# Graph attention layer: weights of the first stage awaited one by one, item products among the projections, later weights and zeroed key buffers during the decode

## The chip, the core and the metric

The kernel runs on one core of a Trainium2 chip. The core has a matrix engine (TensorE, PE in the profile, with its weight loads as PEld), a vector engine (VectorE, DVE), a scalar engine (ScalarE, ACT), a general engine (GpSimd, POOL) and a queue engine (SyncE, SP) that issues transfers. ACT and POOL can issue transfers too. All transfers of the core run on 16 DMA engines. The metric is the device time of one execution in microseconds; less is better.

## The reference

One layer of a graph network over 4096 nodes with 512 features and 8 heads of 64. `adj` is a 4096 x 4096 matrix of 0 and 1.

```
q, k, v = x @ Wq.T + bq, x @ Wk.T + bk, x @ Wv.T + bv        # [4096, 8, 64] each
scores  = einsum('nhd,mhd->hnm', q, k) / 8
scores  = where(adj + eye == 0, -1e9, scores)
ctx     = softmax(scores) @ v
h1      = layer_norm(x + ctx @ Wo.T + bo)
out     = layer_norm(h1 + relu(h1 @ W1.T + b1) @ W2.T + b2)  # hidden width 2048
```

## The kernel before

There are three stages, each a block of its own: all engines meet between two of them.

**First stage**, `project_and_list` (lines 75 to 558). Two works run side by side. PE projects the 4096 rows in 8 groups of 512. A group is 12 chunks: 4 for q (line 277, 12 matmuls each) and 8 for k and v in turn (line 289). Every operand is split into a high part (a copy of ACT) and a low part (a difference of DVE for the weights and the first two groups of x, of POOL for the later groups, line 235), and each product is three matmuls. ACT takes the sums out of PSUM (two buffers for q, four for k and v) and issues the stores to `q_tab` (line 341) and `kv_tab` (line 357). ACT's wait for all weights and both biases is one semaphore (line 322); DVE's queue begins with the bias of k (line 379), which itself waits for ACT's copies of line 328; PE's queue begins with a wait for that bias (line 249).

Beside it the adjacency matrix is read once: 64 tiles of 1 MB through a ring of four buffers (line 186, SP), one DVE reduction each (line 396). Four stores of SP (line 191) put zeros into `cell_tab` out of the first q buffer; ACT waits for them (line 330) ahead of group 0's first eviction, since that writes this buffer. For every 8 tiles DVE counts the cells with a neighbour (`marks`), PE makes prefix sums of the counts at the chunks named in `SUMS` (line 175), DVE works out places from them (`starts`), and POOL scatters eight columns of cells to `cell_tab` (line 223). DVE then works out `past` (line 440) and the number of rounds. After its last group PE makes three products of ones and `past` (line 301), which DVE copies and turns into `it_tile` and `it_reset`, the tile and the reset of each of the items (lines 454 to 462). Only then does DVE come to the decode (line 467): SP has loaded the cells (lines 199 and 201), 90 chained DVE instructions turn them into records, and SP stores these (line 205). For this input one pass of the decode loop is enough.

**Second stage**, `attend` (lines 561 to 939). It works through 162 items of 64 queries by 256 gathered keys. For each POOL issues four gathers (line 706: two of adjacency rows, two of key and value rows), five items ahead; a key buffer (there are six) is filled again only after PE's `pv_done` for its last item. PE transposes the keys (line 754), makes scores (lines 770 and 776), transposes probabilities (787) and multiplies by the values (801). SP loads records and q tiles and stores results, in one queue. DVE zeroes the six key buffers at the start (line 868); rows whose index is out of bounds keep that zero. In SP's step 0 the queue also issues the third stage's weights and vectors, `early` (line 683): 1, 4 and 4 MB, then six broadcasts of 256 KB.

**Third stage**, `feed_forward` (from line 941), uses those weights; it is not changed.

## Time and profile before

| | us |
|---|---|
| three runs: median (lowest to highest) | 2181.76 (2181.22 to 2184.03) |
| the profiled execution | 2180.42 |
| its span | 2178.3 |
| PE busy | 1891.9 (87%) |
| DVE busy | 1270.9 (58%) |
| ACT busy | 943.3 (43%) |
| POOL busy | 764.0 (35%) |

The page's slices show the three stages. The first ends at about 383 us, the second at about 1290, the third is the rest. A busy time is the sum over the span; a timeline row gives the start and the duration of an instruction, and in brackets how long its engine sat idle before it and what ended that. For a transfer the row on a queue (SPq, ACTq) is its issue, not its landing.

### The profile page before, as it was taken

To read this page: it belongs to the slowest core of one execution; us is meant where nothing else is said; L and a number is where in the kernel's file an instruction comes from. 1 tells how busy PE (TensorE), PEld (TensorE's weight loads), DVE (VectorE), ACT (ScalarE), POOL (GpSimd) and SP (SyncE) were. 2 spreads that over 40 slices of the span, in tenths; PEclk is the share of its full clock that TensorE was granted. 3 is DMA by queue.
4 is the path that set the end of the run, shared out by engine and by line. 5 is a ranking of instruction groups with operands and counts; after the bars stand their busy time and mean duration, and the time that the engine had idled before them with its cause. 6 is when DMAs were issued, how large, how long until landed. Compare 5 with 4: busy or idle time off the path is not lost. (4 is left out here: it accounts for less than half of the span.)

```text
span 2178.3 us, 53434 instructions
## 1 busy us (share of the span) xinstructions
PE 1891.9 (87%) x17550; PEld 1575.5 (72%) x17550; DVE 1270.9 (58%) x2671; ACT 943.3 (43%) x2197; POOL 764.0 (35%) x757
## 2 busy tenths in 40 slices
PE   3999990458888888888888857999999999999997
PEld 3777770347676666667766646888888888888886
DVE  5767718446666666666666646544555554555553
...
GB/s 314 418 388 392 342 118 17 256 264 242 234 241 213 210 224 239 225 218 207 203 199 192 187 67 29 30 30 29 29 29 29 29 29 29 29 29 38 29 10 20
DMA packets 183406, 329.83 MB, mean 151 GB/s; under 512 B 58307, under 2 KB 117059, under 8 KB 174656
## 3 DMA queue, kind: packets, MB, share of 16 engines
...
## 5 line engine op out<-in xcount | busy, mean ns | idle before, releaser
L706 POOL DMA_INDIRECT att_adj<-in_adj_tab,att_rec x334 | 328.0, 982 | 185.0 <-issue 96.1
L706 POOL DMA_INDIRECT att_kv<-kv_tab,att_rec x334 | 338.4, 1013 | 131.6 <-issue 77.5
L754 PE MATMUL att_tr_ps<-att_ident,att_kv 128*128 128x128 f32 x1320 | 218.1, 289 | 180.4 <-DMA att_kv<-kv_tab,att_rec 104.6
L1107 PE MATMUL ff_hid_ps<-ff_hT,ff_high 128*128 128x256 f32 x2048 | 371.5, 283 | 1.7 <-DVE ff_hT L1256 1.7
L829 ACT ACTIVATE att_kT<-att_tr_ps 128x512 f32<-128x512 f32 x330 | 200.5, 608 | 370.1 <-PE att_tr_ps L754 356.4
L1107 PEld LDWEIGHTS ff_hid_ps<-ff_hT,ff_high 128*128 128x128 f32 x2048 | 321.5, 190 | 9.5 <-DVE ff_hT L1256 2.1
L1123 PE MATMUL ff_w_ps<-ff_high,ff_hid 128*128 128x512 f32 x1024 | 323.4, 397 | 0.0
L1185 ACT ACTIVATE it_tile<-ff_hid_ps,ff_b 128x256 f32<-128x256 f32 x256 | 107.4, 471 | 477.2 <-PE ff_hid_ps L1107 477.2
L905 DVE TENSOR_REDUCE att_gmax<-att_s_ps 128x4 f32<-128x1024 f32 x164 | 200.8, 1224 | 192.0 <-ACT att_s L842 110.7
L754 PEld LDWEIGHTS att_tr_ps<-att_ident,att_kv 128*128 128x128 f32 x1320 | 142.0, 143 | 214.2 <-issue 188.4
L1107 PE MATMUL ff_hid_ps<-ff_hT,rest_w1T 128*128 128x256 f32 x1024 | 288.9, 282 | 0.0
L842 ACT ACTIVATE att_s<-att_s_ps,att_negm 128x256 f32<-128x256 f32 x652 | 259.0, 508 | 0.0
L1304 DVE TENSOR_TENSOR ff_hid<-it_tile,ff_hid 128x512 fp32r<-128x512 f32 x128 | 88.6, 692 | 287.6 <-ACT ff_hid L1188 282.3
L1123 PEld LDWEIGHTS ff_w_ps<-ff_high,ff_hid 128*128 128x128 f32 x1024 | 184.7, 188 | 36.3
L801 PEld LDWEIGHTS att_o_ps<-att_kv,att_pT 128*64 128x64 f32 x5184 | 164.3, 138 | 62.7 <-issue 62.7
L1123 PE MATMUL ff_w_ps<-rest_w2T,ff_hid 128*128 128x512 f32 x512 | 202.5, 396 | 0.0
L1107 PEld LDWEIGHTS ff_hid_ps<-ff_hT,rest_w1T 128*128 128x128 f32 x1024 | 194.4, 190 | 0.0
L801 PE MATMUL att_o_ps<-att_kv,att_pT 128*64 128x65 f32 x5184 | 186.8, 225 | 0.0
L776 PE MATMUL att_s_ps<-att_kT,att_qT 64*64 64x256 f32 x2624 | 182.3, 394 | 0.0
L850 ACT ACTIVATE att_pT<-att_pT_ps 128x512 f32<-128x512 f32 x324 | 175.4, 598 | 1.2 <-PE att_pT_ps L787 1.0
L787 PE MATMUL att_pT_ps<-att_ident,att_s 128*128 128x128 f32 x1296 | 170.4, 275 | 0.0
L396 DVE TENSOR_REDUCE qkv_red<-qkv_adj 128x32 f32<-128x2048 int32 x64 | 144.6, 2283 | 43.6 <-DMA qkv_adj<-in_adj_tab 42.5
(199 smaller groups left out, 2729.9 us busy)
## 6 DMA issues: line engine op xcount, KB each, us to landing
qkv_adj<-in_adj_tab SPq DMA_DIRECT2D x64, 1024.0 KB, 10.4
...
ctx_rows<-att_orun SPq DMA_DIRECT2D x162, 130.0 KB
...
q_tab<-qkv_q ACTq DMA_DIRECT2D x8, 1024.0 KB, 28.0
...
```

Source lines behind the costliest of these rows:

```text
L396: dve.tensor_reduce(red[:, t // TQ % 2, t % TQ, :], adj[:, t % ADJ, :, :], AX.X, ALU.max, apply_absolute_value=True)\
L706: return pool.indirect_dma_start(out=out, out_offset=None, in_=src, in_offset=bass.IndirectOffsetOnAxis(ap=index.bitcast(U32), axis=0), ** ...
L754: mm = pe.transpose(tr_ps[:, n * P:(n + 1) * P], kv[it.b][:, c, at:at + P], ident[:, :])
L776: mm = pe.matmul(s_ps[to, r, j, u * KEYS:(u + 1) * KEYS], qT[it.b % R3][of, c, :], kT[r][of, c, :], start=False, stop=True, tile_position= ...
L787: mm = pe.transpose(pT_ps[:, j, n * P:(n + 1) * P], s[it.b % R2][:, m, c * P:(c + 1) * P], ident[:, :])
L801: mm = pe.matmul(values_of(j * HB + u)[to, :], pT[:, j, u * CK + c, to], kv[it.b][:, c, at:at + DK + 1], start=c == 0, stop=c == CK - 1, t ...
L829: act.activation(kT[it.b % R2][:, u * HB:(u + 1) * HB, :].rearrange("p c k -> p (c k)"), tr_ps[:, :], ACT.Copy)\
L842: ins = act.activation(s[it.b % R2][:, m, :], s_ps[:, it.b % R2, j, u * KEYS:(u + 1) * KEYS], ACT.Exp, bias=negm[it.b][:, m:m + 1], scale= ...
L850: act.activation(pT[:, j, :, :].rearrange("p c q -> p (c q)"), pT_ps[:, j, :], ACT.Copy).then_inc(pT_read, 1)
L905: dve.tensor_reduce(gmax[it.b][:, :], s_ps[:, it.b % R2, :, :].rearrange("p j (u k) -> p (j u) k", k=KEYS), AX.X, ALU.max)\
L1107: mm = pe.matmul(hid_ps[:, n % 2, j * RF:(j + 1) * RF], part(1, k)[:, i, f * P:(f + 1) * P], hT[l][:, i, :], start=(i, l, k) == todo[0], s ...
L1123: mm = pe.matmul(w2_ps[:, t, :], hid[l][:, n % RING, j * RF + t * P:j * RF + (t + 1) * P], part(2, k)[:, n * FB + j, :], start=start, stop ...
```

## The change

In the first stage the three weight matrices have a semaphore each, and ACT waits for each just ahead of its copy. The biases move to POOL's queue, at its head, and `bk` comes as two rows instead of a broadcast to 128. On DVE the bias of k and the low part of x's second group move behind the low parts of the weights and the first four reductions; PE waits for the bias ahead of its first k chunk. The prefix sums stand two chunks earlier (`SUMS`). The three item products stand at chunks 88, 89 and 92 of 96; ACT reads them into `it_f`, and the arithmetic for `it_reset` and `it_tile` is on POOL, behind its last scatter. There POOL also zeroes the six key buffers, once the q and kv stores have landed. ACT issues the `early` transfers at the end of its queue in the first stage and waits for them there. In `attend` the zeroing and the `early` transfers are gone, and the first two record loads stand ahead of `ident` and `iota`. `layer` places the weights, the vectors and the key buffers at addresses that both stages keep free.

```
--- before.py
+++ after.py
@@ -72,7 +72,9 @@
         engine.sem_inc(passed, 1)
-def project_and_list(nc, a, q_tab, kv_tab, cell_tab, rec_tab, it_tile, it_reset, rounds):
+def project_and_list(nc, a, q_tab, kv_tab, cell_tab, rec_tab, it_tile, it_reset, rounds, early, zero):
...
@@ -143,7 +145,9 @@
         q_ps = ps("q_ps", [P, 2, G])
         kv_ps = ps("kv_ps", [P, 4, D])
         l_ps = ps("l_ps", [P, 2, BANK])
-        w_in, c_in = sem("w_in"), sem("c_in")
+        w_in = [sem(f"w_in_{n}") for n in "qkv"]
+        b_in, c_in = sem("b_in"), sem("c_in")
+        early_in, zero_set = sem("early_in"), sem("zero_set")
         x_in = [sem(f"x_in_{b}") for b in range(2)]
         q_out = [sem(f"q_out_{b}") for b in range(2)]
         kv_out = [sem(f"kv_out_{b}") for b in range(2)]
...
@@ -172,14 +177,15 @@
         TILES = [(n, min(n + BANK, IMAX)) for n in range(0, IMAX, BANK)]
         CHUNKS = 3 * CD
-        SUMS = {10 * (n + 1) + 6: n for n in range(NG)}
+        SUMS = {10 * (n + 1) + 4: n for n in range(NG)}
+        PAST = {88: 0, 89: 1, 92: 2}
+        PAST_READ = {90: 0, 92: 1, 94: 2}
         @block.sync
         def _(sp):
             for n, name in enumerate(("wqT", "wkT", "wvT")):
-                sp.dma_start(w[n][:, :, :], a[name].rearrange("(c p) o -> p c o", p=P)).then_inc(w_in, 16)
-            sp.dma_start(bq[:, :], a["bq"]).then_inc(w_in, 16)
-            sp.dma_start(bk[:, :], a["bk"].rearrange("(a o) -> a o", a=1).broadcast_to([P, D])).then_inc(w_in, 16)
+                sp.dma_start(w[n][:, :, :], a[name].rearrange("(c p) o -> p c o", p=P)).then_inc(w_in[n], 16)
             for t in range(T):
                 if t >= ADJ:
                     wait_alone(sp, passed, (red_done, t - ADJ + 1))
@@ -210,6 +216,9 @@
         @block.gpsimd
         def _(pool):
+            pool.dma_start(bq[:, :], a["bq"]).then_inc(b_in, 16)
+            for row in (0, 32):
+                pool.dma_start(bk[row:row + 1, :], a["bk"].rearrange("(a o) -> a o", a=1)).then_inc(b_in, 16)
             pool.memset(q[0][:, :, :, :], 0.0).then_inc(zeroed, 1)
             for b in range(2):
                 for c in range(HP):
@@ -242,11 +251,26 @@
                 split(g)
             for n in range(NG - 3, NG):
                 scatter(n)
+            pool.wait_ge(tile_read, len(TILES))
+            pool.tensor_scalar(it_f, it_f, float(T - 1), None, op0=ALU.min).then_inc(it_done, 1)
+            pool.memset(it_reset[:, 0:1], 0.0).then_inc(it_done, 1)
+            pool.wait_ge(it_done, 2)
+            pool.tensor_tensor(it_reset[:, 1:IMAX], it_f[:, 1:IMAX], it_f[:, 0:IMAX - 1], ALU.subtract).then_inc(it_done, 1)
+            pool.wait_ge(it_done, 3)
+            pool.tensor_scalar(it_reset[:, :], it_reset[:, :], -RESET, None, op0=ALU.mult).then_inc(it_done, 1)
+            pool.tensor_scalar(it_tile[:, :], it_f, float(P), None, op0=ALU.mult).then_inc(it_done, 1)
+            for b in range(2):
+                pool.wait_ge(q_out[b], 16 * NG // 2)
+                pool.wait_ge(kv_out[b], 16 * NG // 2)
+            for buffer in zero:
+                pool.memset(buffer, 0.0).then_inc(zero_set, 1)
+            pool.wait_ge(zero_set, len(zero))
+            pool.wait_ge(it_done, 5)
             pool.wait_ge(scattered, 16 * T)
         @block.tensor
         def _(pe):
-            pe.wait_ge(bias_done, 4)
             PASSES = ((0, 0), (1, 0), (0, 1))
             weight_part = lambda n, k: (w_high[n][:, :, :], w_low[n][:, :, :])[k]
             row_part = lambda b, k: (x_high[b][:, :, :], x_low[b][:, :, :])[k]
@@ -260,9 +284,19 @@
                 pe.matmul(l_ps[:, 0, at:at + TQ], below[:, :], cnt[:, tiles], start=True, stop=True)
                 pe.matmul(l_ps[:, 0, at + TQ:at + 2 * TQ], ones[:, :], cnt[:, tiles], start=True, stop=True).then_inc(base_done, 1)
+            def items(n):
+                lo, hi = TILES[n]
+                pe.wait_ge(past_done, 1)
+                if n == 2:
+                    pe.wait_ge(tile_read, 1)
+                pe.matmul(l_ps[:, 1 - n % 2, 0:hi - lo], ones[0:T, :], past[:, lo:hi], start=True, stop=True).then_inc(tile_sum, 1)
             def chunk(n):
                 if n in SUMS:
                     sums(SUMS[n])
+                if n in PAST:
+                    items(PAST[n])
             def group(g):
                 b = g % 2
@@ -283,6 +317,8 @@
                         chunk(g * CHUNKS + CD + at)
                         if g == 0 and t == 0:
                             pe.wait_ge(w_low_done, n + 2)
+                            if n == 0:
+                                pe.wait_ge(bias_done, 4)
                         if at >= 4 or g:
                             pe.wait_ge(kv_done, g * 2 * TG + at - 3)
                         for i, l, k in TERMS:
@@ -294,12 +330,6 @@
             for g in range(NG):
                 group(g)
-            pe.wait_ge(past_done, 1)
-            for n, (lo, hi) in enumerate(TILES):
-                if n:
-                    pe.wait_ge(tile_read, n)
-                pe.matmul(l_ps[:, 1, 0:hi - lo], ones[0:T, :], past[:, lo:hi], start=True, stop=True).then_inc(tile_sum, 1)
         @block.scalar
         def _(act):
             def load(g):
@@ -319,15 +349,21 @@
                 act.activation(x_high[g % 2][:, :, :], x[g % 2][:, :, :], ACT.Copy).then_inc(x_high_done, 1)
             split(0)
-            act.wait_ge(w_in, 16 * 5)
             for n in range(3):
+                act.wait_ge(w_in[n], 16)
                 act.activation(w_high[n][:, :, :], w[n][:, :, :], ACT.Copy).then_inc(w_high_done, 1)
             split(1)
             act.wait_ge(bias_done, 1)
+            act.wait_ge(b_in, 16 * 3)
             for row in (0, 32):
                 act.activation(bk_parts[row:row + 1, :], bk[row:row + 1, :], ACT.Copy).then_inc(bias_done, 1)
             act.wait_ge(zeroed, 1 + 2 * HP)
             act.wait_ge(zeros_out, 16 * 4)
+            def items(n):
+                lo, hi = TILES[n]
+                act.wait_ge(tile_sum, n + 1)
+                act.activation(it_f[:, lo:hi], l_ps[:, 1 - n % 2, 0:hi - lo], ACT.Copy).then_inc(tile_read, 1)
             def group(g):
                 b = g % 2
@@ -346,6 +382,8 @@
                     act.wait_ge(kv_out[b], g // 2 * 16)
                 for t in range(TG):
                     at = g * 2 * TG + 2 * t
+                    if g * CHUNKS + CD + 2 * t in PAST_READ:
+                        items(PAST_READ[g * CHUNKS + CD + 2 * t])
                     act.wait_ge(kv_sum, at + 1)
                     act.activation(kv[b][:, t, 0:D], kv_ps[:, at % 4, :], ACT.Copy).then_inc(kv_done, 1)
                     act.wait_ge(kv_sum, at + 2)
@@ -358,6 +396,9 @@
             for g in range(NG):
                 group(g)
+            for dst, src in early:
+                act.dma_start(dst, src).then_inc(early_in, 16)
+            act.wait_ge(early_in, 16 * len(early))
         @block.vector
         def _(dve):
@@ -374,9 +415,6 @@
             link(dve.memset(bk_parts[:, :].bitcast(F32), 0.0))
             link(dve.tensor_copy(pick[0:1, :], ones[0:1, :]))
             dve.tensor_copy(pick[32:33, :], ones[32:33, :]).then_inc(bias_done, 1)
-            dve.wait_ge(bias_done, 3)
-            dve.tensor_tensor(bk_parts[32:33, :], bk[32:33, :], bk_parts[32:33, :].bitcast(F32), ALU.subtract).then_inc(bias_done, 1)
             def split(g):
                 dve.wait_ge(x_high_done, g + 1)
@@ -388,8 +426,6 @@
                 dve.wait_ge(w_high_done, n + 1)
                 dve.tensor_tensor(w_low[n][:, :, :], w[n][:, :, :], w_high[n][:, :, :].bitcast(F32), ALU.subtract)\
                    .then_inc(w_low_done, 1)
-            split(1)
-            dve.wait_ge(c_in, 16 * len(CONSTS))
             def flags(t):
                 dve.wait_ge(adj_in[t % ADJ], t // ADJ * 16 + 16)
@@ -427,9 +463,17 @@
                 link(dve.tensor_tensor(index[:, tiles], place[:, :], dump[:, tiles], ALU.add))
                 dve.sem_inc(placed, 1)
+            for t in range(ADJ):
+                flags(t)
+            dve.wait_ge(bias_done, 3)
+            dve.tensor_tensor(bk_parts[32:33, :], bk[32:33, :], bk_parts[32:33, :].bitcast(F32), ALU.subtract).then_inc(bias_done, 1)
+            split(1)
+            dve.wait_ge(c_in, 16 * len(CONSTS))
             for n in range(NG):
                 for i in range(TQ):
-                    flags(n * TQ + i)
+                    if n * TQ + i >= ADJ:
+                        flags(n * TQ + i)
                     if n and i == TQ - 2:
                         starts(n - 1)
                 marks(n)
@@ -450,16 +494,6 @@
             link(dve.tensor_copy(blocks[:, :], need[:, 1:2]))
             dve.sem_inc(counted, 1)
             dve.sem_inc(cells_free, 1)
-            for n, (lo, hi) in enumerate(TILES):
-                dve.wait_ge(tile_sum, n + 1)
-                link(dve.tensor_copy(it_f[:, lo:hi], l_ps[:, 1, 0:hi - lo]))
-                dve.sem_inc(tile_read, 1)
-            link(dve.memset(it_reset[:, 0:1], 0.0))
-            link(dve.tensor_tensor(it_reset[:, 1:IMAX], it_f[:, 1:IMAX], it_f[:, 0:IMAX - 1], ALU.is_equal))
-            link(dve.scalar_tensor_tensor(it_reset[:, :], it_f[:, :], T - 0.5, it_reset[:, :], op0=ALU.is_gt, op1=ALU.max))
-            link(dve.tensor_scalar(it_reset[:, :], it_reset[:, :], -1.0, RESET, op0=ALU.add, op1=ALU.mult))
-            link(dve.tensor_scalar(it_tile[:, :], it_f, float(T - 1), float(P), op0=ALU.min, op1=ALU.mult))
             count = dve.value_load(blocks[0:1, 0:1], min_val=1, max_val=BLOCKS)
             links_from, LINKS = at, 90
...
@@ -646,8 +678,6 @@
         @block.sync
         def _(sp):
-            sp.dma_start(ident[:, :], ident_in).then_inc(const_in, 16)
-            sp.dma_start(iota[:, :], iota_in).then_inc(const_in, 16)
             count = sp.value_load(rounds[0:1, 0:1], min_val=2, max_val=ROUNDS)
             def rows(tab, it):
@@ -678,12 +708,12 @@
                 if it.reused(1):
                     store(Item(it.k - 1 if it.b == 0 else it.k, NB - 1 if it.b == 0 else it.b - 1))
                 load_rec(it.ahead(REC_AHEAD))
-                if not it.reused(1):
-                    for dst, src in early:
-                        sp.dma_start(dst, src).then_inc(early_in, 16)
             for b in range(NB):
                 load_rec(Item(0, b))
+                if b == 1:
+                    sp.dma_start(ident[:, :], ident_in).then_inc(const_in, 16)
+                    sp.dma_start(iota[:, :], iota_in).then_inc(const_in, 16)
                 if b < Q_AHEAD:
                     load_q(Item(0, b))
             for b in range(NB, REC_AHEAD):
...
@@ -716,8 +745,6 @@
             def load_kv(it):
                 wait_alone(pool, passed, (rec_in[it.b], it.uses))
-                if not it.reused(NB):
-                    wait_alone(pool, passed, (kv_set, it.i + 1))
                 if it.reused(NB):
                     wait_alone(pool, passed, (pv_done, (it.i - NB + 1) * U))
                 for c in range(CK):
@@ -864,8 +891,6 @@
         @block.vector
         def _(dve):
-            for b in range(NB):
-                dve.memset(kv[b][:, :, :], 0.0).then_inc(kv_set, 1)
             dve.memset(mrun[NB - 1][:, :], 0.0).then_inc(init, 1)
             dve.memset(orun[R3 - 1][:, :, :], 0.0).then_inc(init, 1)
             dve.wait_ge(init, 2)
@@ -1356,18 +1381,27 @@
         it_tile = sb("it_tile", [P, IMAX], I32)
         it_reset = sb("it_reset", [P, IMAX], F32)
         rounds = sb("rounds", [P, 2], I32)
-        project_and_list(nc, a, q_tab, kv_tab, cell_tab, rec_tab, it_tile, it_reset, rounds)
         sizes = (("woT", CD, CD * D), ("w1T", CD, CD * F), ("w2T", CF, CF * D))
-        vec = sb("vec", [P, 6, D], F32)
-        with ExitStack() as loaded:
-            w = [loaded.enter_context(nc.sbuf_tensor(f"w_{name}", [P, cols], F32)) for name, _, cols in sizes]
-            early = [(raw[:, :].rearrange("p (c o) -> p c o", c=c), a[name].rearrange("(c p) o -> p c o", p=P))
-                     for raw, (name, c, _) in zip(w, sizes)]
-            early += [(vec[:, n, :], a[name].rearrange("(a o) -> a o", a=1).broadcast_to([P, D]))
-                      for n, name in enumerate(("bo", "g1", "be1", "b2", "g2", "be2"))]
-            attend(nc, early, a["adj_tab"], q_tab, kv_tab, rec_tab, it_tile, it_reset, rounds, ctx_rows, a["ident"], a["iota"])
+        with ExitStack() as ahead:
+            vec = ahead.enter_context(nc.sbuf_tensor("vec", [P, 6, D], F32))
+            w = [ahead.enter_context(nc.sbuf_tensor(f"w_{name}", [P, cols], F32)) for name, _, cols in sizes]
+            kv = [ahead.enter_context(nc.sbuf_tensor(f"kv_{b}", [P, CK, KVW], F32)) for b in range(NB)]
+        early = [(raw[:, :].rearrange("p (c o) -> p c o", c=c), a[name].rearrange("(c p) o -> p c o", p=P))
+                 for raw, (name, c, _) in zip(w, sizes)]
+        early += [(vec[:, n, :], a[name].rearrange("(a o) -> a o", a=1).broadcast_to([P, D]))
+                  for n, name in enumerate(("bo", "g1", "be1", "b2", "g2", "be2"))]
+        project_and_list(nc, a, q_tab, kv_tab, cell_tab, rec_tab, it_tile, it_reset, rounds, early, [b[:, :, :] for b in kv])
+        sb("vec_place", [P, 6, D], F32)
+        with ExitStack() as kept:
+            place = lambda name, cols: kept.enter_context(nc.sbuf_tensor(name, [P, cols], F32))
+            for name, _, cols in sizes:
+                place(f"place_{name}", cols)
+            for b in range(NB):
+                place(f"place_kv_{b}", CK * KVW)
+            attend(nc, kv, a["adj_tab"], q_tab, kv_tab, rec_tab, it_tile, it_reset, rounds, ctx_rows, a["ident"], a["iota"])
         rest = [sb(f"rest_{name}", [P, cols], F32R) for name, _, cols in sizes]
         raw = [it_tile[:, b * BANK:(b + 1) * BANK].bitcast(F32) for b in range(2)]
         xr = it_reset[:, 0:TF * D].rearrange("p (t d) -> p t d", d=D)
```

## Rows read from the trace of the kernel before

**Rows 1.** Stretches of the span: busy time per engine, granted clock, DMA share, GB/s.
```profile
core 0: us, PE busy (x) PEld busy (x) DVE busy (x) ACT busy (x) POOL busy (x), PEclk, DMA share, GB/s
100.00:200.00 100.00, 100.00 (x427) 78.06 (x426) 70.29 (x74) 27.27 (x48) 39.77 (x30) 1.00 1.02 392
...
432.00:462.00 30.00, 8.26 (x78) 6.17 (x77) 1.78 (x5) 4.41 (x10) 0.21 (x1) 0.60 0.85 307
...
500.00:600.00 100.00, 87.15 (x1298) 69.11 (x1299) 66.52 (x175) 68.54 (x171) 76.52 (x78) 1.00 0.79 234
```
**Rows 2.** Line 706, the attention's gathers: duration min/median/max in ns, first and last start.
```profile
L706 POOL DMA_INDIRECT att_adj<-in_adj_tab,att_rec x334: 964/970/1179, 386.9 to 1284.1; - x167
...
L706 POOL DMA_INDIRECT att_kv<-kv_tab,att_rec x334: 1006/1012/1194, 389.4 to 1286.7; - x167
```
**Rows 3.** Timelines of SP, PE and POOL, 410 to 470 us (start, duration, idle before).
```profile
416.27 25.88 SPq L683 DMA_DIRECT2D vec<-in_bo  x1
...
456.90 1.01 PE L770 MATMUL att_s_ps<-att_ident_b,att_maskT 128*128 128x256 bf16 x4 [21.74 <-issue]
...
461.79 1.01 POOL L706 DMA_INDIRECT att_kv<-kv_tab,att_rec  x1 [30.00 <-PE att_o_ps L801]
```
**Rows 4.** Timelines of PE, POOL, SP and DVE, 285 to 383 us, around the decode.
```profile
285.41 0.39 PE L277 MATMUL qkv_q_ps<-qkv_x_high,qkv_w_high_q 128*128 128x512 f32 x1
...
321.31 1.12 PE L301 MATMUL qkv_l_ps<-qkv_past,qkv_ones 64*128 64x512 f32 x2
...
294.40 1.37 POOL L223 DMA_INDIRECT cell_tab<-qkv_word,qkv_index  x1 [2.99 <-DVEq L428]
...
308.62 0.36 SPq L199 DMA_DIRECT2D qkv_adj<-cell_tab  x1
...
382.98 0.35 SPq L649 DMA_DIRECT2D att_ident<-in_ident  x1
...
322.47 0.69 DVE L456 COPY it_tile<-qkv_l_ps 128x512 f32<-128x512 f32 x1 [25.42 <-PE qkv_l_ps L301]
...
331.24 0.59 DVE L481 SCALAR_TENSOR_TENSOR qkv_adj<-qkv_adj,qkv_iota_item 128x416 f32<-128x416 f32 x1 [1.15 <-issue]
...
378.93 0.36 DVE L551 TENSOR_SCALAR qkv_adj<-qkv_adj 128x384 int32<-128x384 f32 x1
```
**Rows 5.** Timelines of PE, ACT and SP, first 50 us.
```profile
33.05 0.77 PE L277 MATMUL qkv_q_ps<-qkv_x_high,qkv_w_high_q 128*128 128x512 f32 x1 [33.05 <-DVE qkv_w_low_q L389]
...
10.04 1.91 ACT L319 ACTIVATE qkv_x_high<-qkv_x 128x2048 fp32r<-128x2048 f32 x1 [0.49 <-DMA qkv_x<-in_xT]
19.19 1.91 ACT L324 ACTIVATE qkv_w_high_q<-qkv_w_q 128x2048 fp32r<-128x2048 f32 x1 [7.25 <-DMA qkv_bk<-in_bk]
...
37.75 0.69 ACT L338 ACTIVATE qkv_q<-qkv_q_ps,qkv_bq 128x512 f32<-128x512 f32 x1 [10.08 <-PE qkv_q_ps L277]
...
11.05 4.15 SPq L191 DMA_DIRECT2D cell_tab<-qkv_q  x4
```
**Rows 6.** DMA issues: size of each, median us from issue to landing.
```profile
cell_tab<-qkv_q SPq DMA_DIRECT2D x4, 577.0 KB, 21.6
...
qkv_w_q<-in_wqT SPq DMA_DIRECT2D x1, 1024.0 KB, 8.1
...
qkv_adj<-cell_tab SPq DMA_DIRECT2D x1, 384.0 KB, 3.0
...
w_w2T<-in_w2T SPq DMA_DIRECT2D x1, 4096.0 KB, 35.7
```
**Rows 7.** Timelines of DVE and POOL: POOL's compute instructions, and one of DVE's beside them.
```profile
0.73 1.80 POOL L213 MEMSET qkv_q<- 128x2048 f32 x1 [0.29 <-POOLq L1412]
...
28.41 2.29 DVE L383 TENSOR_TENSOR qkv_x_low<-qkv_x,qkv_x_high 128x2048 fp32r<-128x2048 f32 x1
...
233.43 4.59 POOL L235 TENSOR_TENSOR qkv_x_low<-qkv_x,qkv_x_high 128x2048 fp32r<-128x2048 f32 x1 [7.87 <-ACT qkv_x_high L319]
...
233.78 4.27 DVE L424 TENSOR_SCALAR qkv_filled<-qkv_cnt 128x8 f32<-128x8 f32 x1
```
**Rows 8.** Line 424 in all eight groups: duration min/median/max in ns.
```profile
L424 DVE TENSOR_SCALAR qkv_filled<-qkv_cnt x8: 170/170/4273, 82.7 to 292.8; 128x8 f32<-128x8 f32 x8
```

130 lines of the change are left out of this document (79 added, 51 removed).

## The prediction, as it was put on record

> **What bounds the kernel now.** I read the time by stretches first. While the projections run, PE is busy in all 100 of 100 us and the DMA engines are full (share 1.02, 392 GB/s), so PE and transfers press together. In the attention PE is busy 87 of 100 us at the full clock; the stretch 432 to 462 stands out, with PE at 8.3 of 30 us, POOL at 0.2 and the DMA engines at 0.85 [rows 1]. Next the attention's gathers: 668 of them between 386.9 and 1286.7, 1.35 us each on average, where one takes 0.97 or 1.01 and 0.30 passes between two [rows 2, 3]. At 1.29 they would need 863 us of the 901. So POOL's own queue sets the attention's pace, and the largest single thing that breaks it is the hole of 30.00 us before 461.79, for which PE is named; PE itself stood 21.74 us. The cause is two steps back: SP needed 25.88 us to issue one broadcast of `early`, behind 9 MB of weights, so the q tile wanted next was issued only behind it, after 442, and the scores began at 456.90 [rows 3].
>
> Between the stages the timelines tell a second story. The last scatter group starts at 294.40, the cells are loaded from 308.62, and they could be decoded some 3 us later. But DVE waits 25.42 us for an item product that stands behind PE's whole last group (321.31), copies and computes, and starts the decode only at 331.24. The decode ends at 379.3 and the next stage's first transfer is issued at 382.98 [rows 4]. In this stretch the decode is alone on the path. In the third stage nothing changes.
>
> **The change, part by part.**
>
> *Start.* ACT's first weight copy begins at 19.19, released by `bk`, and PE at 33.05 [rows 5]. With waits apart, Wq lands at 0.7 + 8.1 = 8.8 [rows 6], ACT is free at 11.9, copies until 13.8, and DVE (x part, then weight part, 2.29 each [rows 7]) is through at about 16.5. PE can start 16 us earlier. But it then has only two q buffers, and ACT may evict the first only after `zeros_out`. These zeros are issued from 11.05 to 15.2, the last at 14.8, and land 21.6 later: 36.4 [rows 5, 6]. DMA is full until then; the smaller `bk` takes 0.26 MB out, 0.7 us at 392 GB/s, so 35.7. ACT evicts in 0.69 and PE's third chunk starts at 36.5. Before, the first sum was ready at 37.75 and a chunk is 12 x 100/427 = 2.8 us, so the third began at 40.4. Of these 3.9 us, about 1.9 go again: the first chunk took 37.75 - 33.05 = 4.7 instead of 2.8, a cold start that I expect once more after a pause of 12 us. PE is **2 us** ahead (0 if the zeros come no sooner, 16 if they were no limit). DVE's earlier first reductions close an empty stretch of the DMA engines, but the adjacency's end was not what PE's last group waited for; it only makes x and the scatters land sooner.
>
> *Prefix sums two chunks earlier, and the chain to the decode.* PE's chunk 84 starts at 285.41 - 2 = 283.4. From the sums' chunk (86, started 5.6 later in the row's terms, 291.0) to the first scatter is 3.4, so 286.8. POOL must be free: it had been idle for 2.99 before 294.40, so it ended its earlier scatters at 291.4 [rows 4], 289.4 when moved with PE, up to 4 earlier because x for the last group lands sooner. I take 288. From first scatter to cell load 14.2, to landing 3.0 behind a second issue 0.3 later: cells at **305.5**, where DVE now waits for them, 25.7 before 331.24. This is the moved wait: no longer PE, but POOL's scatters and their landing.
>
> *Item products.* Three more small products on PE in its last group: 1.12 + 1.12 + 0.4 (the first from [rows 4], the third estimated from its width), no longer behind it; PE ends at 321.3 - 2 + 2.6 = 322, ACT stores kv at 322.7. Nobody waits for these 0.6 us but the next two parts. The arithmetic on POOL is four instructions over 1038 columns and one of a single column, from about 317 (the third read at chunk 94). A POOL instruction with two inputs and 2048 columns takes 4.59, a memset 1.80 [rows 7]; so 2.3 for the difference and 0.9 to 2.3 for each of the others: 5.0 to 9.2. The same work left DVE's path.
>
> *Zeroing on POOL.* Six memsets of 2056 columns at 1.80: 10.8, from the landing of kv at about 330 until 341. They have cover until the decode ends. Without it they would be on the path in front of POOL's first gather.
>
> *What both cost DVE.* A DVE instruction over 8 columns, 0.17 in the median of eight, took 4.27 beside POOL's difference, and ended with it [rows 7, 8]. The decode now has 16 to 20 us of POOL work beside it. Lower end 0: only a part of DVE's kinds was seen held. Upper end 20: every POOL instruction holds DVE throughout. I take 10: during the arithmetic DVE gets one instruction in between two of POOL's (7 of 7 lost, less two that pass: 5), during the memsets it does one or two that aren't held, then waits (5 of 10.8). The Trainium skill, SBUF — State Buffer, section Who interferes with whom, says that VectorE in a two-port mode (copy, cast, tensor_scalar) and GpSimd exclude each other for whole instructions, but that a VectorE instruction with two SBUF inputs is held only by a GpSimd one that reads SBUF. By that rule the 21 first instructions of the decode and all others are held by the arithmetic, and only the tensor_scalar ones by the memsets: 7 + 5 = 12, which would make the whole 2137; the trace agrees as far as the one case goes.
>
> So the decode: 305.5 + (379.3 - 331.2) + 10 = **363.6**; then 3.7 as before to SP's first transfer, 367.3 for 382.98: **15.7 gained**.
>
> *Early transfers on ACT.* They follow the kv store: 2.1 + 9.4 + 1.6 MB at 392 GB/s is 33.4 us, from 322.7 to 356.1, landed at about 357.5. In the attention the second 4 MB took 35.7 with gathers beside it [rows 6]; with that slowness 365. ACT waits for them, so they are the next to bind: below the decode's end by 6 us. In `attend` they free SP's queue: the hole before 461.79 goes, 30.00 less the usual 0.30, **29.7 gained**. What is late next is POOL itself; with 1.29 to 1.31 a gather the rest of the stage keeps its length.
>
> *Order of SP's first transfers.* Two issues of 0.4 ahead of the first record go behind: **0.8 gained**. PE's earlier first transposes (DVE no longer has the memsets) gain nothing, since POOL's queue sets the pace.
>
> Sum: 15.7 + 29.7 + 0.8 = 46.2; 2180.4 - 46.2 = 2134.2. The profiled execution is 1.3 below the median of the runs, 2181.76; I say **2135**.
>
> **The rivals.**
> - *A, forecast:* 2128 to 2141.
> - *B, no lock.* DVE isn't held; the decode ends at 353.6, and now the early transfers bind: 357.5 + 0.6, gain 24.9 instead of 15.7: **2126**. For it: memsets only write. Against: the 4.27.
> - *C, full lock or slow early transfers.* The decode loses 20, or the transfers land at 370 since they share the engines with kv, records and the scatters' rest: gain 6: **2145**.
> - *D, PE starts much earlier*, because the zeros land by 25: PE 13 ahead, decode from 295: **2124**, and then the early transfers end at 346. The full DMA engines up to 36 us speak against it.
> - *E, only part of the hole goes.* If half of the 30 us was PE's low clock (0.60 in that stretch [rows 1]) and comes back elsewhere: **2150**.
> - *F, slower than before.* The attention starts with a cold PE after a pause of some 45 us. An item needs 87.15/100 x 5.2 = 4.5 us of PE at the full clock and 9 at half, 3.8 above POOL's 5.2. If nothing keeps PE busy enough to be granted 2.4 GHz, all items until then go at PE's pace; from 46/3.8 = 12 items on it is slower than before; 16 items give **2196**. Against: the clock was 1.00 from 462 on after a worse pause [rows 1].
> - *G, the moved parts don't matter*, because the cells come late: the whole first stage gains nothing, only the hole goes: **2151**.
>
> **How the numbers follow.** A 0.58, B 0.13, C 0.12, D 0.04, E and G 0.09, F 0.02, others 0.02. The likeliest gives 2135. The range 2121 to 2148 takes in B, C and D and leaves out E, G and F, and a little at the ends of the others. No change is within 0.2% (4.4 us), about what a measurement of this kernel can tell; every case but F and a part of the others is faster: 0.96 faster, 0.01 within, 0.03 slower.
>
> **What would show it.** PE's first chunk at 16 to 17 us, a pause, the third at 36 to 37; an ACT eviction released by `cell_tab`'s zeros. The last scatter group from 286 to 289, decode from 305, its tensor_scalar instructions stretched to over 1 us beside POOL's from 317 and from 330. SP's first attention transfer between 358 and 375. No POOL gap over 2 us after the first gather, the last gather about 870 after the first. Wrong would be: a hole of POOL in the attention still, PE through without a pause at 20 to 36, or a stage end that is released by ACT's wait for the early transfers.

## The result, and the profile after

The changed kernel takes 2130.65 us (median of four runs, 2128.93 to 2133.33). The kernel before, run beside it, takes 2182.13. The ratio is 0.9764, with a 95% interval of 0.9747 to 0.9781, so 51.5 us are gone. The forecast was 2135. The profiled execution took 2129.15 us with a span of 2127.3.

Timelines of PE, ACT and SP of the kernel after, first 50 us (start, duration, what, idle time before and its releaser), which answer to [rows 5]:

```profile
9.39 4.87 SPq L197 DMA_DIRECT2D cell_tab<-qkv_q  x4
...
16.63 0.77 PE L311 MATMUL qkv_q_ps<-qkv_x_high,qkv_w_high_q 128*128 128x512 f32 x1 [16.63 <-DVE qkv_w_low_q L427]
...
38.05 1.27 ACT L374 ACTIVATE qkv_q<-qkv_q_ps,qkv_bq 128x512 f32<-128x512 f32 x2 [15.01 <-issue]
...
38.79 0.80 PE L311 MATMUL qkv_q_ps<-qkv_x_high,qkv_w_high_q 128*128 128x512 f32 x1 [13.57 <-ACT qkv_q L374]
...
46.44 0.39 PE L325 MATMUL qkv_kv_ps<-qkv_w_high_k,qkv_x_high 128*128 128x512 f32 x1
```

Stretches of the same kernel (columns as in [rows 1]):

```profile
38.80:43.00 4.20, 4.20 (x10) 3.37 (x11) 2.91 (x2) 0.52 (x1) 0.00 (x0) 0.50 1.03 433
43.00:50.00 7.00, 7.00 (x29) 5.31 (x29) 6.56 (x4) 1.59 (x3) 0.00 (x0) 0.99 1.01 421
```

PE starts 16.4 us earlier than before. After two chunks it stands still for 13.57 us, because ACT evicts nothing until the zeros of the cell table have landed at 38 (the profile names no releaser for this wait; a run below moves it). PE restarts at a granted clock of 0.50 and has the full one from 43 on. Its first key chunk starts at 46.44.

The same chunk in the kernel before, PE's timeline:

```profile
45.65 0.39 PE L289 MATMUL qkv_kv_ps<-qkv_w_high_k,qkv_x_high 128*128 128x512 f32 x1
```

PE is thus 0.8 us *behind* the kernel before, in spite of its start.

Timelines of POOL, SP, DVE and ACT of the kernel after, 290 to 374 us, which answer to [rows 4]:

```profile
290.23 1.24 POOL L232 DMA_INDIRECT cell_tab<-qkv_word,qkv_index  x1 [0.30 <-issue]
...
299.35 0.96 POOL L232 DMA_INDIRECT cell_tab<-qkv_word,qkv_index  x1 [0.30 <-issue]
...
307.63 0.36 SPq L205 DMA_DIRECT2D qkv_adj<-cell_tab  x1
...
310.86 0.59 DVE L515 SCALAR_TENSOR_TENSOR qkv_adj<-qkv_adj,qkv_iota_item 128x416 f32<-128x416 f32 x1 [18.11 <-DMA qkv_adj<-cell_tab]
...
319.69 3.17 POOL L256 TENSOR_SCALAR it_tile<-it_tile 128x1038 f32<-128x1038 f32 x1 [19.38 <-ACT it_tile L366]
...
323.00 2.06 POOL L259 TENSOR_TENSOR it_reset<-it_tile 128x1037 f32<-128x1037 f32 x1
325.15 3.05 POOL L261 TENSOR_SCALAR it_reset<-it_reset 128x1038 f32<-128x1038 f32 x1
328.28 2.86 POOL L262 TENSOR_SCALAR it_tile<-it_tile 128x1038 int32<-128x1038 f32 x1
333.72 11.19 POOL L267 MEMSET kv<- 128x2056 f32 x6 [2.58 <-DMA kv_tab<-qkv_kv]
...
320.18 1.30 DVE L523 TENSOR_TENSOR qkv_adj<-qkv_adj 128x401 f32<-128x401 f32 x1
321.52 0.58 DVE L524 TENSOR_TENSOR qkv_adj<-qkv_adj 128x401 f32<-128x401 f32 x1
...
323.32 2.16 DVE L523 TENSOR_TENSOR qkv_adj<-qkv_adj 128x385 f32<-128x385 f32 x1
...
329.57 0.36 DVE L532 TENSOR_SCALAR qkv_adj<-qkv_adj 128x384 int32<-128x384 int32 x1
...
333.75 1.99 DVE L541 TENSOR_SCALAR qkv_adj<-qkv_adj 128x384 int32<-128x384 int32 x1
...
330.09 18.43 ACTq L400 DMA_DIRECT2D vec<-in_bo  x1
...
365.74 0.36 DVE L585 TENSOR_SCALAR qkv_adj<-qkv_adj 128x384 int32<-128x384 f32 x1
...
370.38 0.35 SPq L693 DMA_DIRECT2D att_rec<-rec_tab  x1
...
373.02 1.07 POOL L735 DMA_INDIRECT att_adj<-in_adj_tab,att_rec  x1 [28.11 <-DMA att_rec<-rec_tab]
```

DVE now waits for the cells, not for PE, and begins the decode at 310.86 (331.24 before). It ends at 366.10 (379.29 before). The first gather starts at 373.02 instead of 386.89. The issue of one broadcast, 25.88 us long on SP before, takes 18.43 us on ACT, where it now holds up nobody.

Line 735 of the kernel after, the gathers (duration min/median/max in ns, first and last start), and two stretches of the attention (columns as in [rows 1]):

```profile
L735 POOL DMA_INDIRECT att_adj<-in_adj_tab,att_rec x334: 958/962/1177, 373.0 to 1233.9; - x167
L735 POOL DMA_INDIRECT kv<-kv_tab,att_rec x334: 992/1005/1102, 375.7 to 1236.5; - x167
...
400.00:450.00 50.00, 45.44 (x634) 35.96 (x637) 31.87 (x84) 36.72 (x93) 37.94 (x39) 0.95 0.81 245
...
500.00:600.00 100.00, 87.83 (x1332) 69.41 (x1324) 66.81 (x173) 69.88 (x175) 76.52 (x78) 1.00 0.80 240
```

From 400 to 450 POOL is as busy as later on (37.94 of 50, and 76.52 of 100), so no hole is left. First to last gather takes 863.4 us instead of 899.8 [rows 2]. POOL's idle time released by PE is 11.0 us over the stage, 41.6 before, which makes 30.6 of these 36.4. The other 6 are a surprise: every indirect transfer is some 8 ns shorter (medians 962 and 1005 against 970 and 1012).

The sum by stretches of the two profiles is then: decode's end 13.2 earlier, from there to the first gather 6.9 instead of 7.6 (0.7), the gathers 36.4, and the rest of the kernel 0.7 (890.9 and 891.6). Together that is the 51.0 by which the two spans differ.

### The profile page after: what moved, and what is told of

It is laid out like the page before. It is cut to its first block and busy times, and to the rows that moved or that the text cites. A ratio compares the mean times of both kernels' runs of the same rounds, so it can differ in the third digit from the quotient of the medians.

```text
span 2127.3 us, 53433 instructions
## 1 busy us (share of the span) xinstructions
PE 1892.3 (89%) x17550; PEld 1574.0 (74%) x17550; DVE 1266.0 (60%) x2657; ACT 945.5 (44%) x2200; POOL 780.8 (37%) x771
## 5 line engine op out<-in xcount | busy, mean ns | idle before, releaser
L735 POOL DMA_INDIRECT kv<-kv_tab,att_rec x334 | 335.7, 1005 | 102.3 <-issue 79.4
L781 PE MATMUL att_tr_ps<-att_ident,kv 128*128 128x128 f32 x1320 | 217.4, 288 | 152.4 <-DMA kv<-kv_tab,att_rec 148.9
L781 PEld LDWEIGHTS att_tr_ps<-att_ident,kv 128*128 128x128 f32 x1320 | 141.1, 143 | 186.2 <-issue 106.6
L828 PEld LDWEIGHTS att_o_ps<-kv,att_pT 128*64 128x64 f32 x5184 | 164.2, 137 | 62.5 <-issue 62.5
L828 PE MATMUL att_o_ps<-kv,att_pT 128*64 128x65 f32 x5184 | 186.8, 225 | 0.0
```

Source lines behind the costliest of these rows:

```text
L735: return pool.indirect_dma_start(out=out, out_offset=None, in_=src, in_offset=bass.IndirectOffsetOnAxis(ap=index.bitcast(U32), axis=0), ** ...
L781: mm = pe.transpose(tr_ps[:, n * P:(n + 1) * P], kv[it.b][:, c, at:at + P], ident[:, :])
L828: mm = pe.matmul(values_of(j * HB + u)[to, :], pT[:, j, u * CK + c, to], kv[it.b][:, c, at:at + DK + 1], start=c == 0, stop=c == CK - 1, t ...
```

## Experiments

### The two kernels again: does the faster gather belong to the kernel?

The kernels unchanged, one after the other on one chip.

> The kernel before once more, for its gathers' pace on the chip of this call. The attention lost 36.4 us between its first and its last gather by the change, where the hole in POOL's queue was 29.7. Theory 1 (the rest is the pace of POOL on that occasion, not the change): the median gathers differ between e1 and e2 by under 2 ns and the distance from first to last gather by 30 us. Theory 2 (the change makes the gathers themselves 8 ns shorter, 5 us in all): e1 has 970 and 1012 ns again, e2 962 and 1005, and the distance differs by 36 us.

> The changed kernel once more beside e1. Span near 2127 where its pace is 962 and 1005 ns, 2132 to 2133 where it is 970 and 1012 as in the kernel before. First gather at 373.

The kernel before took 2180.99 us and the kernel after 2132.24. The gathers' line of both profiles (duration min/median/max, first and last start), the kernel before:

```profile
L706 POOL DMA_INDIRECT att_adj<-in_adj_tab,att_rec x334: 965/971/1215, 386.6 to 1285.4; - x167
```

and after:

```profile
L735 POOL DMA_INDIRECT att_adj<-in_adj_tab,att_rec x334: 958/962/1196, 372.4 to 1235.7; - x167
```

The difference of 9 ns is there again, and the distance from first to last gather differs by 35.5 us (898.8 and 863.3 in these rows). So it belongs to the kernel and not to the occasion of one profile. The span of the second run was 2130.4 and not near 2127 as expected at this pace.

### The early transfers back on SP

```diff
-            for dst, src in early:                      # ACT, first stage
-                act.dma_start(dst, src).then_inc(early_in, 16)
-            act.wait_ge(early_in, 16 * len(early))
...
+                if not it.reused(1):                    # SP, attention
+                    for dst, src in early:
+                        sp.dma_start(dst, src).then_inc(early_in, 16)
...
+            sp.wait_ge(early_in, 16 * len(early))
```

> The changed kernel with one part undone: the nine early transfers are again in SP's queue, step 0 of the attention. My theory: SP stands 26 us in one issue, POOL has a hole of 29 to 30 us, all of it is paid: 28 to 32 us slower than the changed kernel, so 2159 to 2163. The first stage ends where it did (370.4), since the decode and not the early transfers ended it. Rival: the hole is partly the cold clock's and the transfers cost only 10 to 20 us; then under 2153.

It took 2163.24 us (2162.01 to 2166.84), ratio to the kernel before 0.9912 (0.9895 to 0.9928). SP's, POOL's and DVE's timelines of this kernel:

```profile
403.03 26.93 SPq L710 DMA_DIRECT2D vec<-in_bo  x1
...
450.55 1.00 POOL L736 DMA_INDIRECT kv<-kv_tab,att_rec  x1 [31.59 <-PE att_o_ps L829]
...
332.02 11.40 POOL L267 MEMSET kv<- 128x2056 f32 x6 [1.18 <-DMA kv_tab<-qkv_kv]
...
334.68 1.33 DVE L536 TENSOR_SCALAR qkv_adj<-qkv_adj 128x384 int32<-128x384 int32 x1
336.04 1.93 DVE L538 TENSOR_SCALAR qkv_adj<-qkv_adj 128x384 int32<-128x384 int32 x1
```

The blocked issue and the hole are back, and the kernel is 32.6 us slower than the changed one. Not all of this is the hole: against the expectation, the first stage does not end where it did. SP's first transfer of the attention is at 372.60 instead of 370.38. The decode takes 57.8 us here and 55.3 in the changed kernel, because POOL's memsets begin at 332.02 instead of 333.72 and more of DVE's tensor_scalars lie beside them. The move of these transfers alone is worth some 32 us; about 2 of them come from that shift. The gathers stay at medians of 963 and 1006 ns: what shortened them isn't the move of the transfers.

### The zeros from the buffer that is needed later

The zeros of the cell table are written from the second q buffer, so ACT waits for them ahead of the second group instead of the first.

```diff
-                                     q[0][:, :, :, :].rearrange("p t c q -> p (t c q)")[:, 0:FILL // 2]).then_inc(zeros_out, 16)
+                                     q[1][:, :, :, :].rearrange("p t c q -> p (t c q)")[:, 0:FILL // 2]).then_inc(zeros_out, 16)
...
-            pool.memset(q[0][:, :, :, :], 0.0).then_inc(zeroed, 1)
+            pool.memset(q[1][:, :, :, :], 0.0).then_inc(zeroed, 1)
...
-            act.wait_ge(zeros_out, 16 * 4)
...
+                if g == 1:                              # in group(g)
+                    act.wait_ge(zeros_out, 16 * 4)
```

> The changed kernel with the zeros for cell_tab taken out of the second q buffer, and ACT's wait for them moved to the second group: nothing else is left out. Theory 1: the wait for the zeros (38.05) is what ate the early start; then PE has no pause at 25 to 38.8 but a short one for the bias until about 32, every later chunk comes 12 to 13 us sooner, the last scatters start at 277 to 279, the decode near 297, and its end at about 353 is then behind the early transfers, which land at 361 - 13 = 348: SP's first transfer in the attention near 357.5, 12 to 13 us faster than the changed kernel, near 2118. Rival (adjacency-bound): the sums' chunks wait for the counts, which come with the adjacency stream, last count at 262.7; then PE stands at the prefix sums, and the gain is under 6 us.

It took 2119.61 us (2114.21 to 2124.66), ratio 0.9717 (0.9701 to 0.9733). The median is 11 us less than the changed kernel's. The four runs lie 10 us apart, and the profiled one is the fastest, 14.9 us below the profiled run of the changed kernel. PE's and DVE's timelines:

```profile
32.72 0.47 PE L325 MATMUL qkv_kv_ps<-qkv_w_high_k,qkv_x_high 128*128 128x512 f32 x1 [2.76 <-DVE qkv_bk_parts L471]
...
296.99 0.59 DVE L516 SCALAR_TENSOR_TENSOR qkv_adj<-qkv_adj,qkv_iota_item 128x416 f32<-128x416 f32 x1 [18.08 <-DMA qkv_adj<-cell_tab]
```

The pause of 13.57 us is gone; one of 2.76 is left, for the low part of the bias, which the change put behind DVE's first reductions. PE's first key chunk is 13.7 us earlier, and 264 us later the decode still starts 13.9 us earlier. The early start that the change prepares thus reaches the decode at nearly its full length once the wait for the zeros is out of its way; in the changed kernel that wait cancels it.

### The bias loads back on SP

```diff
-            pool.dma_start(bq[:, :], a["bq"]).then_inc(b_in, 16)        # and bk's two rows
...
+            sp.dma_start(bq[:, :], a["bq"]).then_inc(b_in, 16)          # and bk's two rows
```

> The changed kernel with the loads of bq and bk back on SP, behind the weights; POOL's queue then begins with its memset, as before the change. All of POOL's indirect transfers, from the first scatter near 108 us on, take 958 ns in the changed kernel and 967 in the one before, on the same chip. Theory 1 (the three direct transfers at the head of POOL's queue set this): the scatters take 967 again, the gathers 970 and 1012, first to last gather about 870, and the kernel is 4 to 6 us slower, near 2136. Theory 2 (it comes from something else of the change, such as where tensors or code lie): 958, 962 and 1005 stay, and the time stays within 2 us of the changed kernel's.

It took 2129.79 us (2128.6 to 2130.75), ratio 0.9759 (0.9742 to 0.9776), the same as the changed kernel. Scatters and gathers keep their medians, 958, 962 and 1005 ns. The theory that POOL's first transfers set the pace falls. SP's and ACT's timelines show what this order does to the zeros:

```profile
10.79 3.44 SPq L200 DMA_DIRECT2D cell_tab<-qkv_q  x4
...
37.52 1.27 ACT L374 ACTIVATE qkv_q<-qkv_q_ps,qkv_bq 128x512 f32<-128x512 f32 x2 [14.88 <-issue]
```

They are issued from 1.4 us later than in the changed kernel, and ACT goes on 0.5 us earlier.

### The key buffers zeroed by ACT

```diff
-            for buffer in zero:
-                pool.memset(buffer, 0.0).then_inc(zero_set, 1)
...
+            for buffer in zero:        # ACT, once kv is stored, ahead of the broadcasts
+                act.activation(buffer, iota_item[:, 0:KVW].unsqueeze(1).broadcast_to([P, CK, KVW]),
+                               ACT.Copy, scale=0.0).then_inc(zero_set, 1)
```

> The changed kernel with the six key buffers zeroed by ACT (a copy scaled by 0), between its three weight transfers and the six broadcasts. POOL's arithmetic for the items stays. Theory 1 (POOL's work holds DVE, arithmetic and memsets apart): the decode gets shorter only by what its instructions lost beside the memsets, 2.4 us, from 55.3 to 52.9, and the broadcasts land no later than 361.5, before the decode's end at 363.7: 2 to 2.5 us faster. Rival (the arithmetic's two-input reads do not matter, all of the 7.1 is the memsets'): 48.2, and then the early transfers bind, 4 to 5 us faster. Rival 2 (ACT's broadcasts, issued behind its copies, land later than 366): the same or slower.

It took 2126.22 us (2125.44 to 2126.86), ratio 0.9742 (0.9725 to 0.9759). The decode runs from 310.38 to 363.3, which is 52.9 us instead of 55.3 with POOL's memsets beside it and 48.1 with nothing beside it. So of the 7.2 us that the decode lost, the memsets made 2.4 and the item arithmetic the other 4.8. The median is 4.4 us below the changed kernel's, where 2 to 2.5 were expected; the two profiled executions lie 2.3 apart. What the medians show beyond that was not taken apart.

### The prefix sums two chunks later again

```diff
-        SUMS = {10 * (n + 1) + 4: n for n in range(NG)}
+        SUMS = {10 * (n + 1) + 6: n for n in range(NG)}
```

> The changed kernel with the prefix sums two chunks later again, as before. Theory 1: the last scatter group waits for its places, 286.8 + 5.6 + 3 = 295 instead of 290.2, and everything until the attention comes 4.5 to 5 us later: near 2135.5. Rival (POOL's earlier scatters and the landing of the stores set the cell load): under 2 us.

It took 2134.83 us (2130.71 to 2140.1), ratio 0.979 (0.9767 to 0.9814). POOL's and SP's timelines:

```profile
295.87 1.37 POOL L232 DMA_INDIRECT cell_tab<-qkv_word,qkv_index  x1 [3.59 <-DVEq L464]
...
305.12 0.96 POOL L232 DMA_INDIRECT cell_tab<-qkv_word,qkv_index  x1 [0.30 <-issue]
...
309.25 0.36 SPq L205 DMA_DIRECT2D qkv_adj<-cell_tab  x1
```

The last group of scatters starts 5.6 us later than in the changed kernel, but the cells are loaded only 1.6 us later. From the start of the last scatter to the cell load 8.3 us had passed in the changed kernel, and 4.1 pass here. So something else than the issue of the scatters held their landing there, and the store of the q tile was the suspect: it is issued 0.8 us ahead of the last scatter in the changed kernel, and 5.9 here. The four runs lie too far apart (9 us, two near 2131 and two near 2139) to say what the two chunks are worth in the total.

### All remedies together

The zeros from the second q buffer and the zeroing on ACT, as above. Besides, the last prefix sums stand one chunk earlier, the sixth scatter group goes ahead of POOL's last split, and the six broadcasts are issued by SP in the attention, where no 9 MB stand ahead of them any more:

```diff
+        SUMS = {10 * (n + 1) + (4 if n < NG - 1 else 3): n for n in range(NG)}
...
+                if g == NG - 1:                         # POOL
+                    scatter(g - 2)
...
+                if not it.reused(1):                    # SP, attention: the six vectors only
+                    for dst, src in early: sp.dma_start(dst, src).then_inc(early_in, 16)
```

> A version made of the parts: zeros out of the second q buffer (e4), zeroing on ACT (e6), the last prefix sums one chunk earlier (83), the scatter of group 5 ahead of the last x difference on POOL, and the six broadcasts back in SP's queue in the attention's step 0 while the 9 MB stay on ACT in the first stage. Expected: last scatters from 273 to 274, decode from 291, to 343 to 344 with the arithmetic's 4.8 us; the 9 MB land near 343.5. SP's first attention transfer at 347 to 348, 8 to 9 us before e4. The broadcasts in the attention cost nothing if only 9 MB ahead of them filled SP's queue: near 2110. If they stop SP's queue or POOL by themselves, 1 to 10 us of it are lost.

It took 2115.13 us (2112.66 to 2116.57), ratio 0.9691 (0.9676 to 0.9707), 5 us more than expected; the decode starts at 295.9 where 291 was expected. Whether it beats the kernel with the zeros' move alone is not shown: the profiled executions take 2113.91 and 2114.21, and that kernel's runs reach from 2114 to 2125. The first gather comes 3.3 us sooner here, but the gathers take 2.0 us more and the rest of the kernel 1.0. SP's timeline in the attention:

```profile
380.48 0.33 SPq L716 DMA_DIRECT2D vec<-in_bo  x1
```

The broadcast that took SP 25.88 us to issue takes 0.33 once the weights aren't ahead of it. The scatters end 2.6 us earlier than with the zeros' move alone, and the cells only 1.3. SP's, POOL's and ACT's timelines around them:

```profile
285.42 0.96 POOL L232 DMA_INDIRECT cell_tab<-qkv_word,qkv_index  x1 [0.30 <-issue]
...
292.65 0.36 SPq L205 DMA_DIRECT2D qkv_adj<-cell_tab  x1
...
285.08 0.38 ACTq L374 DMA_DIRECT2D q_tab<-qkv_q  x1
```

The cells follow the last scatter by 7.2 us, and a store of 1 MB is issued 0.3 us ahead of it. Over the kernels so far, with both stores of ACT ahead of the last scatter's start (us):

| kernel | q store ahead | kv store ahead | cell load behind |
|---|---|---|---|
| changed | 0.8 | 12.2 | 8.3 |
| this one | 0.3 | 11.2 | 7.2 |
| zeros from the other buffer | 3.1 | 14.5 | 5.9 |
| before | 6.0 | 17.4 | 4.9 |
| later sums | 5.9 | 17.4 | 4.1 |

The three other kernels that share the changed one's order up to here, and its second run, give 8.1 to 8.8; the second run of the kernel before gives 4.6. The cells come later where a store is close, but the distances of the two stores largely move together, so the table can't tell which of them counts.

### The last q tile stored behind the last kv tile

The kernel above with one move (arguments shortened):

```diff
-                act.dma_start(q_tab[...], q[b]...).then_inc(q_out[b], 16)   # ahead of the kv evictions
+                if g < NG - 1:
+                    act.dma_start(q_tab[...], q[b]...).then_inc(q_out[b], 16)
...
+                if g == NG - 1:                                             # behind kv's store
+                    act.dma_start(q_tab[...], q[b]...).then_inc(q_out[b], 16)
```

> The kernel of e8, with one move: the last group's q tile is stored behind its kv tile, so nothing but the kv store of the group before stands among the last scatters. Theory 1 (the landing of the last scatters is held up by the store issued beside them, which moves 1 MB through the same 16 engines): the cells are loaded 4.3 to 5 us after the issue of the last scatter instead of 7.2, that is at about 290 instead of 292.65, the decode ends 2.5 us sooner and the kernel takes about 2112.5. Rival (what holds them is the kv store of the group before and the adjacency and x transfers, or PE's and POOL's own pace): cells at 292 to 293 and a time within 1 us of e8. Second rival: cells come sooner, but the second 1 MB store now stands ahead of the early transfers and nothing is left of the gain: also within 1 us, with the cells at 290.

It took 2114.49 us (2110.44 to 2115.49, five runs), ratio 0.9681 (0.9667 to 0.9694). POOL's, SP's and ACT's timelines:

```profile
285.27 0.96 POOL L232 DMA_INDIRECT cell_tab<-qkv_word,qkv_index  x1 [0.30 <-issue]
...
290.76 0.36 SPq L205 DMA_DIRECT2D qkv_adj<-cell_tab  x1
...
309.23 1.96 DVE L537 CAST qkv_adj<-qkv_adj 128x384 int32<-128x384 f32 x1
```

The cells come 5.5 us after the last scatter instead of 7.2, and 1.9 us sooner. The 1.7 us are more than the 0.7 by which kernels with the same order differ, so the q store had held up the landing of the scatters, but by less than Theory 1 said (4.3 to 5 us after it): what makes the 5.5 longer than the 4.1 seen before is open, and the kv store of the group before, 11.3 us ahead of the last scatter, is a candidate that wasn't tried. But the decode now takes 54.3 us instead of 52.85. It has moved by 2.1 us against POOL's item arithmetic, which stays at 306 because ACT hands over the last product there. So other instructions of DVE now meet POOL's four. In both kernels six casts and tensor_scalars lie beside them; here each of the six takes 0.7 to 1.6 us more than alone, in the kernel above two take their usual 0.36. SP's first attention transfer is 0.7 us earlier (352.36 against 353.04), and the time is the same as that of the kernel above. This is the second rival's total for a reason that it did not name.

### The zeroing on POOL alone, in the kernel before

```diff
+            for b in range(2):                          # POOL, end of the first stage
+                pool.wait_ge(q_out[b], 16 * NG // 2)
+                pool.wait_ge(kv_out[b], 16 * NG // 2)
+            for buffer in zero:
+                pool.memset(buffer, 0.0).then_inc(zero_set, 1)
...
-            for b in range(NB):                         # DVE, attention
-                dve.memset(kv[b][:, :, :], 0.0).then_inc(kv_set, 1)
```

> The kernel before with one part of the change alone: the key buffers get an address that is kept through both stages, and GpSimd zeroes them in the first stage, once the projections are stored, instead of VectorE at the start of the attention. Everything else is as before, the late decode and the hole of 30 us included. Theory 1 (the memsets hold VectorE's tensor_scalar instructions of the decode alone): the decode, 331.2 to 379.3 before, takes 48.1 + 2.4 = 50.5, the first gather moves from 387 to about 389, and the kernel takes 2182 + 2.4 = 2184.5. Rival 1 (they hold no more than can be made up, or VectorE's six memsets at the start of the attention were on the path): 2180 to 2182.5. Rival 2 (the addresses of the key buffers set the pace of the indirect transfers): medians of 958 and 992 to 996 instead of 964 and 1006, and some 5 us less: about 2179.

It took 2183.01 us (2181.98 to 2186.09, ten runs), ratio 1.0005 (0.9996 to 1.0014). POOL's and DVE's timelines:

```profile
329.01 11.58 POOL L250 MEMSET kv<- 128x2056 f32 x6 [22.54 <-DMA kv_tab<-qkv_kv]
...
329.56 2.27 DVE L469 TENSOR_SCALAR it_tile<-it_tile 128x1038 int32<-128x1038 f32 x1
332.97 0.59 DVE L488 SCALAR_TENSOR_TENSOR qkv_adj<-qkv_adj,qkv_iota_item 128x416 f32<-128x416 f32 x1 [1.15 <-issue]
```

The same tensor_scalar in the kernel before, with POOL idle:

```profile
329.39 0.70 DVE L462 TENSOR_SCALAR it_tile<-it_tile 128x1038 int32<-128x1038 f32 x1
```

Here the memsets fall on another part of DVE's work, and the 50.5 us of decode that Theory 1 named did not come. The one tensor_scalar beside them takes 2.27 us instead of 0.70. The decode's first two-input instructions, which are all that DVE does beside the later memsets, take 0.59 and less, as in the kernel before, and the decode's length is 48.1 as there. So a memset of POOL holds DVE's tensor_scalar and lets the two-input instructions pass. The cost of the same 11 us of memsets was 2.4 in the changed kernel, 1.6 here, and 4.9 in the kernel with the early transfers back on SP (57.8 less 48.1 and the arithmetic's 4.8). The key buffers now stand at fixed addresses, but the gathers keep 970 and 1012 ns: the addresses don't set the pace.

### Other semaphore numbers in the kernel before

```diff
+        spare = [sem(f"spare_{n}") for n in range(6)]
```

> The kernel before with six more semaphores named in the first stage and used by nothing, so that every later semaphore of the program has another number. Only for the open question of the pace. If the numbers of the semaphores (or of the queues behind them) set it, the scatters take 954 to 958 and the gathers 958 and 996 in the median, and the time is about 2176; if not, 963 to 967, 964 and 1006, and 2180 to 2183.

It took 2181.58 us, with scatters of 968 ns and gathers of 970 and 1012 in the median. The semaphores' numbers don't set the pace either.

## Why the prediction was right, and where it was not

**The total** came out 4.4 us below the forecast, and inside both ranges. The forecast's own case happened: the decode starts when the scatters' cells land, the hole of the attention goes, nothing new is on the path. But it was right to 0.2% partly by luck, because errors of both signs met. Between the two profiled spans the gain is 51.0 us where 46.2 were forecast: the first stage gave 2.6 less, the hole 0.9 more, and 5.8 within the gathers and 0.7 behind them were not forecast at all.

**Start: the mechanism was right, the size missed by 2.8 us.** PE at 16.5 (measured 16.63), the pause, and ACT's wait for the zeros were foreseen. The zeros landed at 38, not at 35.7. SP issued them 1.7 us earlier than before, but the four issues took 4.87 us instead of 4.15 and their landing 23.9 instead of 21.6. My reading, which no run isolated, is that the transfers beside them had moved forward too, and the DMA engines were full either way (shares of 1.03 and 1.04 from 10 to 36). It fits that with the bias loads on SP the zeros were issued from 1.4 us later and ACT still went on at 37.52. So PE was 0.8 us behind instead of 2 ahead. The cold start after the pause was real: two chunks from 38.79 to 46.44 are 7.65 us, by the forecast 7.5. Rival D (the zeros land by 25) is excluded. Its price of a free start, 13 us of PE, was right: the zeros' move to the other buffer gave 13.7 at PE and 13.9 at the decode.

**Decode start: 305.5 forecast, 310.86 measured.** Two terms failed. The last scatter group started at 290.2 instead of 288. As the forecast said, POOL was the limit and scatters without a gap up to it. But its last split, ahead of them, began only 1.4 us earlier than before (265.24 and 266.59), where I had counted on 2 and more. And from the first scatter to the cell load it took 17.4 us instead of 14.2. I had taken over 14.2 from [rows 4] as if the landing did not depend on what is stored beside the scatters. In the kernel before the q store is issued 6.0 us ahead of the last scatter, here 0.8. The run with the q store moved away shows it as one cause: 7.2 us from the last scatter to the cell load fell to 5.5. The rest of the 8.3 in the changed kernel wasn't taken apart.

**Cost of the lock: 10 forecast, 7.2 measured.** The failed term is the memsets'. The split by parts was 5 for the arithmetic and 5 for the memsets; it is 4.8 and 2.4 (the run with zeroing on ACT). In the arithmetic two errors met. POOL's four instructions take 11.1 us and not 5.0 to 9.2, since a tensor_scalar over 1038 columns takes 2.9 to 3.2 us, more than a difference of as many columns (2.06). But they took only 4.8 of those 11.1 from DVE. In the memsets DVE's two-input instructions are not held at all and only the tensor_scalar ones are, as [rows 7] could not tell. The Trainium skill, SBUF — State Buffer, section Who interferes with whom, tells two-input instructions apart by whether the GpSimd one reads SBUF, and the trace agrees: 2.16 beside the difference, which reads, and 0.56 to 0.59 beside the memsets, which only write.

The section also calls the lock exclusive and, for the two-port modes, lasting for the whole instruction. There the trace differs. During POOL's first tensor_scalar (319.69 to 322.86) one two-input instruction of DVE took 1.30 instead of 0.58, and the three after it took their usual 0.58, 0.56 and 0.56. During its last (328.28 to 331.14) a tensor_scalar of DVE, at 329.57, took its usual 0.36. So the sum of 7 + 5 that I had worked out from that rule was too high: it took every instruction beside the arithmetic as lost, and counted the tensor_scalars beside the memsets at whole memsets. How much is lost goes by what happens to lie beside what. In the kernel with the early transfers back on SP it was 9.7, close to the forecast's 10, from the same work of both engines. Rival B (no lock) is excluded by the 2.16 and 1.99, rival C (20 us) by the 55.3.

**Decode's end to first gather.** The end was forecast at 363.6 and came at 366.1: 5.4 later in its start, 2.8 cheaper in the lock. The order of SP's first transfers was to give 0.8 and gave 0.7. The first stage is thus worth 13.9 us, not 16.5. Rival G (the moved parts gain nothing) is excluded.

**Early transfers.** They were to land at 357.5, ahead of the decode's end, and DMA fell idle at 361, 5 us ahead of it. They did not bind and were the next to do so, as forecast, with 5 us of cover instead of 6.

**The hole: 29.7 forecast, 30.6 measured** in POOL's waits for PE. With these transfers moved back POOL waits 41.9 us for PE, 30.9 more than in the changed kernel. Rival E (half of it comes back) and rival F (a cold PE sets the pace) are excluded: the granted clock is 0.50 from 373 to 400, but 0.95 from 400 to 450, and PE never held POOL for long.

**The signs that were named.** PE's first chunk (16.63), the pause and SP's first transfer (370.38) came as named. The third chunk (38.79 for 36 to 37), the last scatter group (290.2 for 286 to 289) and the decode (310.86 for 305) came later. Of the decode's tensor_scalars only one was stretched to over 1 us (1.99); beside the arithmetic it was two-input instructions and casts that took 0.99 to 2.16.

**What the forecast did not have:** 6.4 us of POOL's own gather time (660.0 instead of 666.4). I had said that the rest of the stage keeps its length. It is seven to nine nanoseconds on each indirect transfer, from the first scatter at 108 us on, in every kernel that carries the change and in none without it. The bias loads on POOL, the early transfers, the zeros, the key buffers' addresses and the semaphores' numbers were each undone or done alone, and none is its cause. What is, stays open; where the code of POOL lies wasn't tried. Without these 6 us the total would have been 2137.
